# A recurrent cell's state product, split into its two summands and put on four column tiles

**Trace summary.** The page is one execution under the profiler, slowest core; times in us unless marked ns, Lnnn a source line. Parts: engine busy times, 40 slices in busy tenths (PEclk is TensorE's granted clock), DMA queues, the critical chain, the costliest instruction groups (busy, mean ns, idle before and its releaser), DMA issues.

```text
span 2145.8 us, 96665 instructions
## 1 busy us (share of the span) xinstructions
PE 1975.3 (92%) x43413; PEld 1322.2 (62%) x43546; DVE 1571.2 (73%) x2521; ACT 1035.1 (48%) x1797; POOL 1243.8 (58%) x1531
## 2 busy tenths in 40 slices
PE   3899999999999999999999999999999888898896
PEld 1466666666666666666666676666666654455453
DVE  3788889888878888888888888887888523434243
ACT  1556566565656565656656565655565421111110
POOL 2877777776767777767767777767788400000000
PEclk8999999999999999999999999999999979999998
DMA  3010011101101101111010100101010100000000
GB/s 106 12 43 33 33 62 43 53 23 42 61 34 45 41 33 52 45 50 43 23 62 33 63 33 33 62 33 49 36 43 23 43 11 1 1 6 1 6 6 6
DMA packets 22651, 76.49 MB, mean 36 GB/s; under 512 B 3680, under 2 KB 5216, under 8 KB 21984
## 3 DMA queue, kind: packets, MB, share of 16 engines
q1 hardware_dynamic: 22240, 70.30, 8.8%
HBM read 18.91 MB, written 1.05 MB: 9 GB/s over the span
## 4 chain that ended last, share of the span: by engine, by line
PE 82%; DVE 6%; issue 5%; ACT 2%; DVEq 0%; POOL 0%; POOLq 0%; ACTq 0%
PE big L453 24%; PE big L505 14%; PE big L462 8%; PE low L519 8%; PE big L735 7%; PE big L481 6%; PE low L559 6%; PE low L569 3%; ACT gates L908 2%; DVE sq L1161 2%; DVE kept_part L1158 2%; PE big L475 2%; PE low L528 1%; PE low L534 1%; DVE new_part L1159 1%
## 5 line engine op out<-in xcount | busy, mean ns | idle before, releaser
L453 PE MATMUL big<-wqkv_s,x 128*128 128x512 f32 x1152 | 565.4, 620 | 19.7 <-issue 10.2
L337 POOL TENSOR_TENSOR rot<-rot 128x1024 f32<-128x1024 f32 x192 | 453.2, 2360 | 62.8 <-DVE rot L1011 62.5
L359 POOL TENSOR_TENSOR rot<-rot,rn 128x1024 f32<-128x1024 f32 x192 | 365.3, 1903 | 11.5 <-POOL rn L353 0.2
L505 PEld LDWEIGHTS big<-v,probT 32*32 32x32 f32 x24576 | 263.8, 104 | 164.3 <-issue 124.4
L505 PE MATMUL big<-v,probT 32*32 32x64 f32 x24576 | 310.5, 226 | 42.9 <-issue 38.8
L453 PEld LDWEIGHTS big<-wqkv_s,x 128*128 128x128 f32 x1152 | 207.4, 194 | 207.0 <-issue 181.7
L794 ACT ACTIVATE sq<-big 128x1024 f32<-128x1024 f32 x192 | 196.6, 1024 | 164.0 <-PE big L453 164.0
L1010 DVE TENSOR_TENSOR rot<-big,tab 128x1024 f32<-128x1024 f32 x192 | 233.0, 1213 | 43.8 <-ACT sq L794 35.1
L1020 DVE TENSOR_REDUCE ss<-sq 128x16 f32<-128x1024 f32 x192 | 229.7, 1215 | 18.1 <-ACT sq L794 16.7
L1011 DVE TENSOR_TENSOR rot<-big,tab 128x1024 f32<-128x1024 f32 x192 | 232.9, 1213 | 0.0
L735 PEld LDWEIGHTS big<-sq,cellh 128*128 128x128 f32 x1020 | 134.0, 190 | 159.6 <-DVE sq L1161 159.6
(11 more groups left out here) (127 smaller groups left out, 2822.9 us busy)
## 6 DMA issues: line engine op xcount, KB each, us to landing
kT<-kT SPq DMA_DIRECT2D x48, 512.0 KB, 3.5
v<-v SPq DMA_DIRECT2D x48, 512.0 KB, 3.4
wqkv_s<-wk SPq DMA_DIRECT2D x6, 512.0 KB, 3.5
wqkv_s<-wq SPq DMA_DIRECT2D x6, 512.0 KB, 3.5
wqkv_s<-wv SPq DMA_DIRECT2D x6, 512.0 KB, 3.9
wo_s<-wo SPq DMA_DIRECT2D x6, 512.0 KB, 3.5
w_s<-w SPq DMA_DIRECT2D x6, 341.0 KB, 3.3
w_s<-w SPq DMA_DIRECT2D x6, 192.0 KB, 3.6
```

Source lines behind the costliest of these rows:

```text
L337: pool.tensor_tensor(rot[:, buf, :], rot[:, buf, :], rot2[:, buf, :], ALU.add).then_inc(s["add_" + name], 1)
L359: pool.tensor_tensor(kv_order(rot[:, buf, :]), kv_order(rot[:, buf, :]), rn[:, t, :].unsqueeze(2).broadcast_to([P, HEADS, DH]), ALU.mult). ...
L453: mm = pe.matmul(big[:, slot, 512 * half:512 * half + 512], x[:, g, 2 * c + w].rearrange("p b i -> p (b i)"), wqkv_s[:, INNER * k + 512 * ...
L505: mm = pe.matmul(big[32 * row:32 * row + 32, slot, 256 * b + 64 * q:256 * b + 64 * q + 64], probT[32 * b:32 * b + 32, w, h % 2, h // 2, ha ...
```

**Timings so far.**

| what | before |
|---|---|
| time, median of three runs | 2145.77 us (2144.8 to 2152.26) |
| the profiled execution's own time | 2147.56 us |
| its span in the profile | 2145.8 us |
| TensorE busy, share of the span | 1975.3 us, 92% |
| weight loads of TensorE | 1322.2 us, 62% |
| VectorE busy | 1571.2 us, 73% |
| ScalarE busy | 1035.1 us, 48% |
| state products (L735), busy | 154.5 us in 1020 matmul records |
| tanh (L908), busy and idle before | 46.9 us and 326.5 us, 256 times |
| mean granted TensorE clock | 0.977 |

**Computes.**

```python
def step(h, xt):
    cell_inputs = jnp.concatenate([xt, h], axis=-1)
    m = cell_inputs @ weight + bias
    g_act = m[:, :units]
    c_act = m[:, units:]
    c = jnp.tanh(c_act)
    g = jax.nn.sigmoid(g_act + 1.0)
    h_new = g * h + (1.0 - g) * c
    return (h_new, h_new)
...
x = x + _L0_ffn_ref(_L0_cond_ref(x, ...), ...)
x = x + _L1_ffn_ref(_L1_cond_ref(x, cond_1024, ...), ...)
```

**Patch.** The state is half the kept part minus the new part. Instead of one product with the finished state, TensorE now takes one of the kept part with `cellk` (`cellh` halved) and one of the new part with `celln` (`cellh` negated), both added into the same PSUM columns. Each of these is cut into four pieces of 32 output rows for either half, eight small matmuls, 16 a step instead of two. VectorE still forms the state, for the next kept part, the turning of finished chunks and the output. The wait of TensorE is on the kept and the new part, and where it reads `hist` it now waits for it there.

```diff
+        cellk = sb("cellk", [P, 2 * D])
+        celln = sb("celln", [P, 2 * D])
...
-        parts_ready = sem("parts_ready")
+        kept_ready = sem("kept_ready")
+        new_ready = sem("new_ready")
...
+            def recurrent(at, weights, of):
+
+                for half in range(2):
+                    for rows in range(0, P, 32):
+                        mm = pe.matmul(big[rows:rows + 32, 0, at + B * half:at + B * half + B],
+                                       weights[:, D * half + rows:D * half + rows + 32], of, start=False, stop=True,
+                                       skip_group_check=True)
+                return mm
...
-                pe.wait_ge(h_ready, n + 1)
-                for half in range(2):
-                    mm = pe.matmul(big[:, 0, at + B * half:at + B * half + B], cellh[:, D * half:D * half + D],
-                                   hist[:, n - 1, :] if n > 0 else h0[:], start=False, stop=True,
-                                   skip_group_check=True)
+                if n == 0:
+                    pe.wait_ge(h_ready, 1)
+                    mm = recurrent(at, cellh, h0[:])
+                else:
+                    pe.wait_ge(kept_ready, n)
+                    recurrent(at, cellk, kept_part[:, t % 2, :])
+                    pe.wait_ge(new_ready, n)
+                    mm = recurrent(at, celln, new_part[:, t % 2, :])
                 mm.then_inc(cell_mm, 1)
                 warmers = STEP_WARMERS
                 if t == 0 and k > 0:
+                    pe.wait_ge(h_ready, n + 1)
...
                 if t in (20, 36, 52):
                     pe.wait_ge(q_at, QSTEPS * (k + 1))
+                    pe.wait_ge(h_ready, n - 2)
...
+            link(dve.tensor_scalar(cellk[:], cellh[:], 0.5, None, ALU.mult))
+            link(dve.tensor_scalar(celln[:], cellh[:], -1.0, None, ALU.mult))
...
+                dve.wait_ge(gate_ready, n + 2)
                 dve.wait_ge(h_ready, n + 1)
-                dve.wait_ge(gate_ready, n + 2)
-                dve.scalar_tensor_tensor(kept, update, 1.0, last, ALU.add, ALU.mult).then_inc(parts_ready, 1)
-                dve.scalar_tensor_tensor(new, update, -1.0, candidate, ALU.add, ALU.mult).then_inc(parts_ready, 1)
-                dve.wait_ge(parts_ready, 2 * n + 2)
+                dve.scalar_tensor_tensor(kept, update, 1.0, last, ALU.add, ALU.mult).then_inc(kept_ready, 1)
+                dve.scalar_tensor_tensor(new, update, -1.0, candidate, ALU.add, ALU.mult).then_inc(new_ready, 1)
+                dve.wait_ge(new_ready, n + 1)
+                dve.wait_ge(kept_ready, n + 1)
                 dve.scalar_tensor_tensor(hist[:, n, :], kept, 0.5, new, ALU.mult, ALU.subtract).then_inc(h_ready, 1)
```

More of the change, by code:

```diff
@@ L1189 @@
 GELU_SET = 10
-CELL_AT = 26
+CELL_AT = 28
 ORDER = ("K0", "Q0", "K1", "Q1")
```

**After the run.** Faster: a run takes 3.6% less time than it did.

The changed kernel takes 2075.32 us (median of four runs, 2065.95 to 2079.58) against 2149.02 us for the kernel before beside it: a ratio of 0.9644, 95% interval 0.9607 to 0.9681. The changed kernel is faster by 3.6%, inside the predicted range of 2050 to 2122 us and 5 us under the predicted 2080 us.

The account below looks back on a forecast made before the run. The prediction took a serial loop of 1.43 us steps as the bound, with TensorE becoming it after: 0.75 us of fillers plus 0.42 of pairs, about 1.17 us. Saving 0.26 us over 255 steps, 66 us, gives 2080 us, range 2050 to 2122.

Parts of the forecast that it names:

- The loop of 1.43 us steps: Where the change acts, a serial loop of 256 cell steps, 1.43 us each, was said to bound the kernel.
- Small tiles overlap: In TensorE's state products, small tiles were said to overlap at about 13 ns a pair, so 16 pairs take 0.21 us.
- the tanh follows the new part's products by 0.4 us: Tanh begins about 0.4 us after the new part's products start, not 0.65, including some 0.2 for the last pair.
- TensorE itself becomes the bound: In each loop step, fillers of about 0.75 us and 32 pairs of 0.42 us make about 1.17 us on TensorE.
- The state's 0.20 us: In each cell step, the 0.20 us from the new part's end to the state's end comes off the path.
- The strongest way to the slower side: 128-row tiles might not overlap: 32 pairs at 33 ns plus fillers make 1.8 us, 2240 us; chance of slower 0.14.
- Issue gaps: Gaps of 0.28 us among short instructions; one in every second step would give back half of the gain.
- the forecast 0.26: The loop's step was forecast to fall by about 0.26 us, over 255 steps 66 us.

**Why the prediction was right.**

The main cause of the gain is the column tiles: with them alone, the product still taken of the finished state, the kernel ran at 0.9715 of the time before, and the step fell from 1.43 to 1.17 us, because the tanh followed the products' start by 0.38 us in place of 0.65. VectorE's two waits, which the diff exchanges in passing, are enough for the rest: alone they gave 0.992, and with the tiles 0.9644, the ratio of the whole change. The split into a kept and a new part added nothing to these two, since TensorE's third filler (a `warm` product of 512 columns in bf16) stood in its place: with the split the step is 1.12 us of TensorE's work, without it 1.10 us of chain through the state. That the two come out so alike is chance. The whole change with the waits in their old order was not run; by an estimate its chain would be 0.95 us, its step with two fillers, and 0.06 for the order, 1.01 us, still under TensorE's 1.12, so the split could have given the rest as well as the waits did.

- **The loop of 1.43 us steps is what bounds the kernel where the change acts.** Right: in the profiled executions the loop became 70.4 us shorter and the span 68.0 us; the medians lie 74 us apart.
- **Small tiles overlap, so 16 pairs take about 0.21 us, and the tanh follows the new part's products by 0.4 us.** Right in the sum, 0.39 us, by two errors that cancel. The 16 loads of one part start within 0.12 us (1801.85 to 1801.97), under 8 ns a pair and not 13, and behind the new part's 16 it takes another 0.27 us to the tanh, where the forecast put some 0.2. That the tiles overlap is right. The Trainium skill (TensorEngine Tiling (Array Packing), Key Properties) says that different tiles can load and multiply in parallel; the trace agrees, as each of those loads lasts 110 ns by its own record.
- **TensorE itself becomes the bound, at about 1.17 us a step.** Right in kind and nearly in size: 1.12 us in a typical step, 0.36 of products and 0.76 of fillers, and 1.17 as the mean. The forecast had 0.42 for 32 pairs and 0.75 for the fillers; the pairs themselves take 0.24 us, and another 0.12, which it left out, pass before the filler's load starts. With two fillers in place of three the step fell to 0.95 us and the time to 2026.47 us.
- **The state's 0.20 us comes off the path.** It does, but beside the exchanged waits it gave nothing. With the split the chain of VectorE, TensorE and ScalarE is no longer what sets the step: TensorE's work is. Without the split, tiles and exchanged waits gave a step of 1.10 us, which is no longer than the 1.12 us with it. The split pays only with a filler less: 0.95 us with it against 1.10 without, and 0.9479 against 0.9614 of the time.
- **The order of the waits was left out of the sum.** It was in the diff and not priced: 0.06 us a step, 15 us over the loop. The forecast of the total did not need it, since it went by TensorE's occupancy, which the split made the bound; but in the kernel with tiles and without the split it is the difference between 2078.79 and 2063.64 us.
- **The strongest way to the slower side, tiles of 128 rows that do not overlap, at 1.8 us a step.** It did not happen, since 16 pairs start within 0.12 us. The nearest that was run is the split with full products in place of the tiles: 1.53 us a step and 2169.48 us. There the second set of products puts 0.44 us into the chain, more than the 0.28 us that it saves by not waiting for the state, and the products follow the kept part by 0.05 us, so it is the chain and not TensorE's work that sets that step.
- **Issue gaps.** Gaps of 0.28 us as among small products elsewhere did not show in the typical step.

What the total owes to luck: the typical step gained 0.31 us, more than the forecast 0.26, but 14 steps with the input product rose from 1.51 to 1.63 us and 42 others stand at 1.21 to 1.23, so the mean gained 0.276 us and the sum came out near the forecast.

**What to carry to other kernels.**

In a serial loop of tiny products (128x128 weights, eight columns moving), try column tiles first: here four weight loads in 0.52 us became sixteen in 0.22 us. Before taking an operation off a chain, do two sums. One is what the engine that receives the work already does in a step, fillers included; if it is the longer one, the shorter chain buys nothing until the filler goes. The other is what the extra work puts into the chain itself: 0.44 us with full products, 0.12 with tiles, against 0.28 us saved. And where one instruction waits for two semaphores, try both orders and look in the chain of waits for a step of the sequencer behind the late one.

**What the runs showed of the hardware.**

- **The order of two waits costs 0.06 us a step.** From tanh to kept part it was 0.28 us with the tanh waited for last and 0.22 us with it first, and only the first chain has a step of VectorE's sequencer in it. The Trainium skill (Perfetto Trace Analysis, Identifying Dependency Chains) says that an instruction which waits on several engines may have extra instructions for the further waits put before it. The chain agrees with that; which of two waits is put there is seen here only from the two orders.
- **Going from column tiles back to full products costs about 0.12 us.** With tiles alone the filler's load starts 0.24 us after the first of 16 pairs (1801.52 to 1801.76), though in the whole change a second set of 16 starts after 0.12. Behind full products, without tiles, the filler's load began while the last product loads were still running (1801.40, the loads to 1801.57). The change from fp32 to bf16 is not the reason: in the kernel with tiles, exchanged waits and two fillers, an fp32 load of 128x128 behind the tiles also starts 0.24 us after the first of them (1801.15 to 1801.39). The Trainium skill (TensorEngine Tiling (Array Packing), Key Properties) says that a change of the tiling mode drains TensorE, and the trace agrees.
- **The granted clock held with TensorE less busy.** The windows of the kernel with tiles, exchanged waits and two fillers, and of the whole change; the columns are stretch, us, busy us of PE, PEld, DVE, ACT and POOL with instructions, granted clock, DMA share, GB/s:

```profile
1850.00:1930.00 80.00, 60.76 (x1290) 28.57 (x1312) 38.30 (x234) 13.25 (x72) 0.00 (x0) 1.00 0.02 6
```

```profile
1850.00:1930.00 80.00, 75.19 (x2357) 41.43 (x2390) 38.40 (x224) 12.56 (x68) 0.00 (x0) 1.00 0.02 7
```

  TensorE is busy 60.76 of 80 us in the one and 75.19 in the other, and the granted clock is 1.00 in both, its higher level (2.4 GHz). In the whole change with two fillers it is 1.00 in that stretch too. Whether it holds with one filler or none was not tried.
